# A fused attention and mixture-of-experts block: reordered first and last rounds, two more score additions by transfer

**Trace summary.** How to read it: one execution, slowest core, us unless ns; L and a number is a source line. 1 busy time by engine, 2 the same in 40 slices (tenths; PEclk the granted TensorE clock), 3 DMA queues, 4 the chain that set the end, 5 groups by cost and what they waited for, 6 DMA issues and landing times.

```text
span 604.9 us, 18890 instructions
## 1 busy us (share of the span) xinstructions
PE 479.3 (79%) x7575; PEld 365.0 (60%) x7575; DVE 549.0 (91%) x698; ACT 358.4 (59%) x860; POOL 315.4 (52%) x254
## 2 busy tenths in 40 slices
PE   1766767287998989899979879899888979789561
PEld 1445765165767667677657657667666767566341
DVE  6997999999999999979999998899999999894852
ACT  3787355166765657578637456686564747355831
POOL 4578888787788786222444522224425224443164
PEclk9998659599998989999989999999999999898975
DMA  9999916468788877665687766566767766762999
GB/s 242 275 375 326 340 47 224 97 142 185 140 197 199 165 163 152 140 123 106 132 213 168 136 142 133 115 120 127 155 143 134 165 128 129 150 119 52 286 116 140
DMA packets 86180, 100.47 MB, mean 166 GB/s; under 512 B 6544, under 2 KB 69072, under 8 KB 82256
## 3 DMA queue, kind: packets, MB, share of 16 engines
q0 software_dynamic: 25472, 48.13, 43.3%
q1 hardware_dynamic: 60528, 51.11, 29.9%
q10 hardware_dynamic: 96, 0.03, 0.0%
HBM read 44.56 MB, written 28.47 MB: 121 GB/s over the span
## 4 chain that ended last, share of the span: by engine, by line
DVE 37%; PE 28%; issue 11%; DMA 10%; ACT 7%; POOL 3%; SPq 2%; POOLq 0%; DVEq 0%; ACTq 0%
PE part_ps L991 7%; DVE EXY L1334 7%; DVE Bb L1288 7%; DVE EXY L1280 6%; DVE EXY L1322 5%; DMA z_dram<-XH 5%; PE bank L1026 5%; DVE WW L1314 4%; PE bank L1016 4%; PE bank L867 4%; DMA WW<-w_dram 3%; PE bank L1003 2%; PE bank L959 1%; DVE WW L1342 1%; DMA z_dram<-EXY 1%
## 5 line engine op out<-in xcount | busy, mean ns | idle before, releaser
L1334 DVE TENSOR_TENSOR EXY<-EXY,VW 128x2048 f32<-128x2048 f32 x64 | 145.9, 2282 | 15.6 <-ACT EXY L736 9.1
L991 PE MATMUL part_ps<-EXY,ident 32*32 32x384 f32 x4096 | 126.0, 510 | 27.6 <-DVE EXY L1334 19.3
L550 POOL DMA_INDIRECT z_dram<-XH x72 | 126.8, 1761 | 29.4 <-issue 19.8
L563 POOL DMA_DIRECT2D EXY<-Bb x29 | 27.5, 949 | 188.3 <-DVE Bb L1288 179.9
L544 POOL DMA_INDIRECT xs_dram<-XH,slot x64 | 109.0, 1703 | 19.5 <-issue 19.5
L991 PEld LDWEIGHTS part_ps<-EXY,ident 32*32 32x32 f32 x4096 | 68.0, 105 | 68.4 <-issue 23.5
L786 ACT ACTIVATE parts<-part_ps 128x1536 f32<-128x1536 f32 x32 | 46.5, 1453 | 80.2 <-PE part_ps L991 80.2
L749 ACT ACTIVATE WW<-bank,WW 128x128 f32<-128x128 f32 x288 | 82.7, 383 | 17.1 <-PE bank L1016 17.1
L1016 PE MATMUL bank<-WW 128*128 128x128 f32 x576 | 81.4, 286 | 7.6 <-DMA WW<-w_dram 4.7
L1026 PE MATMUL bank<-WW 128*128 x576 | 86.4, 296 | 0.0
L1016 PEld LDWEIGHTS bank<-WW 128*128 128x128 f32 x576 | 74.9, 202 | 10.2 <-DMA WW<-w_dram 5.9
(11 more groups left out here) (176 smaller groups left out, 639.2 us busy)
## 6 DMA issues: line engine op xcount, KB each, us to landing
EXY<-Bb POOLq DMA_DIRECT2D x29, 1024.0 KB
WW<-w_dram SPq DMA_DIRECT2D x72, 258.0 KB
xs_dram<-Bb POOLq DMA_DIRECT2D x6, 780.0 KB, 10.2
XH<-xs_dram SPq DMA_DIRECT2D x72, 65.0 KB, 2.4
z_dram<-EXY SPq DMA_DIRECT2D x8, 512.0 KB, 6.6
out<-in_L_attn_x SPq DMA_DIRECT2D x8, 512.0 KB, 11.0
EXY<-in_L_attn_x SPq DMA_DIRECT2D x7, 512.0 KB, 5.7
x_bg<-in_L_attn_x SPq DMA_DIRECT2D x6, 512.0 KB
```

Source lines behind the costliest of these rows:

```text
L550: pool.indirect_dma_start(out=z_dram, in_=ysb[:, k % NYS, :], in_offset=None, out_offset=bass.IndirectOffsetOnAxis(ap=xs[:, k % NXS, D + 1 ...
L991: ins = pe.matmul(part_ps[cols, i, 0:3 * N], ident[rows, rows], triple(n)[rows, :, key * N:(key + 1) * N], start=(g == 0), stop=(g == H // ...
L1334: ins = dve.tensor_tensor(view(triple(n)[:, ev_at(n) + d, :]), view(triple(n)[:, e_at(n), :]), keys(VW[:, m, d, 0, p0:p0 + HP, :]), ALU.mult)
```

**Starting point.**

| what | value |
|---|---|
| median of 3 runs | 607.41 us (606.64 to 611.38) |
| the profiled execution's own time | 606.72 us |
| its span | 604.9 us |
| VectorE (DVE) busy | 549.0 us, 91% |
| TensorE (PE) busy | 479.3 us, 79% |
| ScalarE (ACT) busy | 358.4 us, 59% |
| GpSimd (POOL) busy | 315.4 us, 52% |
| VectorE idle before a value product (L1334), ended by the exponential (L736) | 9.1 us in 5 waits, the longest 3.2 us |

**Computes.**

```python
def attn(x, w_qkvw, w_out):            # 16 heads, head size 2
    q, k, v, w = ...                   # splits of x @ w_qkvw
    attn = softmax(q @ k.T * 2 ** -0.5)
    return (attn @ v) * w @ w_out

def ffn(x, ...):                       # 8 experts, one for each token
    feats = x.reshape(-1, 128)
    expert = argmax(feats @ centroids.T, axis=1)
    alpha = sigmoid(sum(feats * centroids[expert], -1))
    ys = ...                           # xs + relu(layernorm(xs) @ W1.T + b1) @ W2.T + b2
    y = ys[expert]
    return alpha * y + (1 - alpha) * feats

xn = layernorm(x)
out = x + attn(xn, w_qkvw, w_out) * silu(ffn(xn, ...))
```

**Patch.** The maxima of the second half of the tokens (`route_max(1)`) are taken before the wait for the stores of `xn`. The sums of tiles 1 and 2 are made by transfers, which GpSimd starts ahead of its scatters 11 and 20, and the first rounds' work is put in another order. In each round the subtraction comes before both value products. One feed-forward tile goes from round 28 to round 10, and in round 28 the sums come one tile earlier. In the last rounds the exponential comes ahead of a copy, more gates and products are taken in round 30, 31 or both, and the last six units are added to `x` on VectorE and stored plainly by SyncE's queue; their `x` is loaded into the room of `QK` and `Bb`.

```diff
-FFN = [0] * FFN_AT + [2, 3, 3, 3, 3, 4] + [2, 2, 2, 2, 3, 3, 2, 4] * 2 + [2, 2, 3, 3, 4]
+FFN = [0] * FFN_AT + [2, 3, 3, 3, 3, 4] + [2, 2, 3, 2, 3, 3, 2, 4] + [2, 2, 2, 2, 3, 3, 2, 4] + [2, 2, 3, 3, 3]
-DVE_ADDS = 3
+DVE_ADDS = 1
+EARLY_ADDS = {11: 1, 20: 2}
-GATES = {NS - 3: 3, NS - 2: 6, NS - 1: 5}
-PRODUCTS = {NS - 2: 2, NS - 1: 6}
+GATES = {NS - 3: 3, NS - 2: 9, NS - 1: 2}
+PRODUCTS = {NS - 2: 2, NS - 1: 8}
+WHOLE = 10
...
-    return (0, 0, 1) if step_uses(n) else (0, 0, 2)
+    return (0, 0, 1) if step_uses(n) or n == NS - 4 else (0, 0, 2)
...
+            sp.wait_ge(prod_ready, NS)
+            sp.wait_ge(added, 16 * (NS - DVE_ADDS))
+            for u in range(WHOLE, NU):
+                sp.dma_start(x_home[u - WHOLE].rearrange("p (k d) -> p k d", d=D), fin_rows(xf, u)).then_inc(xl_in, 16)
             for n in range(NYS):
                 sp.wait_ge(y_out[n], 16 * (FT // NYS))
...
-            sp.wait_ge(prod_ready, NS)
-            sp.dma_start(x_last.rearrange("p (k d) -> p k d", d=D), fin_rows(xf, NU - 1)).then_inc(xl_in, 16)
             sp.wait_ge(x_out, 16 * NG)
-            sp.wait_ge(res_ready, NU)
-            sp.dma_start(fin_rows(outf, NU - 1), z_home[NU - 1].rearrange("p (k d) -> p k d", d=D)).then_inc(last_out, 16)
+            for u in range(WHOLE, NU):
+                home = z_home[u] if u == NU - 1 else proj_home[u]
+                sp.wait_ge(res_ready, u + 1)
+                sp.dma_start(fin_rows(outf, u), home.rearrange("p (k d) -> p k d", d=D)).then_inc(last_out, 16)
...
             for t in range(SCATTER_FIRST):
+                if t in EARLY_ADDS:
+                    add_score(EARLY_ADDS[t])
                 scatter(t)
...
-                if n < NS - DVE_ADDS:
-                    add_score(n + DVE_ADDS)
+                if n + 3 < NS:
+                    add_score(n + 3)
...
-            for u in range(NU - 1):
+            for u in range(WHOLE):
                 add_res(u)
...
-            exp(1)
             for u in range(E, 2 * E):
                 evac_w(u)
+            exp(1)
...
+                    if 1 <= n < NS - 1:
+                        exp(n + 1)
                     if alone is not None:
                         evac("one_oT", alone, 0, next_bank("one_oT", alone, 0))
-                    if 1 <= n < NS - 1:
-                        exp(n + 1)
...
+            route_max(1)
             dve.wait_ge(xhat_pool, NG)
             for n in range(NXN):
                 dve.wait_ge(xn_out[n], 16 * ((NG + NXN - 1 - n) // NXN))
-            for n in range(2):
-                if n:
-                    product_a(n, n)
-                else:
-                    dve.wait_ge(zeroed, 16 * (FT // FILL))
-                product_b(n, n)
-                add_on_vector(n)
-                if n == 0:
-                    route_max(1)
-                else:
-                    route_ahead(1)
-                halved = None
-                for half in (SZ // 2, SZ // 4, SZ // 8, SZ // 16):
-                    halved = halve(n, half, halved)
-                subtract(n, halved)
+            dve.wait_ge(zeroed, 16 * (FT // FILL))
+            product_b(0, 0)
+            add_on_vector(0)
+            halve_and_subtract(0)
+            product_a(1, 1)
+            product_b(1, 1)
+            route_ahead(1)
+            exp_v(0, 0)
+            exp_v(0, 1)
             route_second()
...
-            exp_v(0, 0)
-            exp_v(0, 1)
             product_a(2, 2)
             product_b(2, 2)
-            add_on_vector(2)
+            halve_and_subtract(1)
...
+                if u < WHOLE:
+                    ins.then_inc(res_ready, 1)
+                else:
+                    own.step(dve, ins)
+                    dve.wait_ge(xl_in, 16 * (NU - WHOLE))
+                    dve.tensor_tensor(home, home, x_home[u - WHOLE], ALU.add).then_inc(res_ready, 1)
...
                 if up:
                     halved = halve(n + 2, SZ // 16, halved)
+                    subtract(n + 2, halved)
                 if n + 1 < NS:
                     exp_v(n + 1, 0)
-                if up:
-                    subtract(n + 2, halved)
-                if n + 1 < NS:
                     exp_v(n + 1, 1)
```

More of the change, by code:

```diff
@@ L358, in program @@
         z_home += [xnT[:, u * NF:(u + 1) * NF] for u in range(NI)]
-        x_last = QK[:, :, :, :, :, :].rearrange("p a b c r h -> p (a b c r h)")[:, 0:NF]
+        x_home = [QK[:, :, :, :, :, :].rearrange("p a b c r h -> p (a b c r h)")[:, n * NF:(n + 1) * NF] for n in range(4)]
+        x_home += [Bb[:, n * NF:(n + 1) * NF] for n in range(4)]
         def tok_of(b):
@@ L469, in _ @@
                 sp.dma_start(z_home[u].rearrange("p (k d) -> p k d", d=D), fin_rows(z_dram, u)).then_inc(z_in[u], 16)
-            sp.wait_ge(prod_ready, NS)
-            sp.dma_start(x_last.rearrange("p (k d) -> p k d", d=D), fin_rows(xf, NU - 1)).then_inc(xl_in, 16)
             sp.wait_ge(x_out, 16 * NG)
-            sp.wait_ge(res_ready, NU)
-            sp.dma_start(fin_rows(outf, NU - 1), z_home[NU - 1].rearrange("p (k d) -> p k d", d=D)).then_inc(last_out, 16)
-            sp.wait_ge(last_out, 16)
-            sp.wait_ge(res_out, 16 * (NU - 1))
+            for u in range(WHOLE, NU):
+                home = z_home[u] if u == NU - 1 else proj_home[u]
+                sp.wait_ge(res_ready, u + 1)
+                sp.dma_start(fin_rows(outf, u), home.rearrange("p (k d) -> p k d", d=D)).then_inc(last_out, 16)
+            sp.wait_ge(last_out, 16 * (NU - WHOLE))
+            sp.wait_ge(res_out, 16 * WHOLE)
         @block.gpsimd
@@ L1360, in result, with halve_and_subtract @@
                                   VW[:, q // 2, :, 1, HP * (q % 2):HP * (q % 2) + HP, :], ALU.mult).then_inc(f_ready, 1)
-            dve.wait_ge(xhat_pool, NG)
-            for n in range(NXN):
-                dve.wait_ge(xn_out[n], 16 * ((NG + NXN - 1 - n) // NXN))
-            for n in range(2):
-                if n:
-                    product_a(n, n)
-                else:
-                    dve.wait_ge(zeroed, 16 * (FT // FILL))
-                product_b(n, n)
-                add_on_vector(n)
-                if n == 0:
-                    route_max(1)
-                else:
-                    route_ahead(1)
+            def halve_and_subtract(n):
                 halved = None
@@ L1379, in _ @@
                 subtract(n, halved)
+            route_max(1)
+            dve.wait_ge(xhat_pool, NG)
+            for n in range(NXN):
+                dve.wait_ge(xn_out[n], 16 * ((NG + NXN - 1 - n) // NXN))
+            dve.wait_ge(zeroed, 16 * (FT // FILL))
[7 more added lines that the diff above has]
+            exp_v(0, 1)
             route_second()
@@ L1384, in _ @@
             dve.tensor_tensor(w1v[:, :, F:], out_ps[:, 0:E * FC].rearrange("p (e c) -> p e c", e=E),
-                      b1T.rearrange("p (e c) -> p e c", e=E), ALU.add).then_inc(w1_ready, 1)
-            exp_v(0, 0)
-            exp_v(0, 1)
+                              b1T.rearrange("p (e c) -> p e c", e=E), ALU.add).then_inc(w1_ready, 1)
             product_a(2, 2)
             product_b(2, 2)
-            add_on_vector(2)
+            halve_and_subtract(1)
             def product(u):
@@ L1397, in product @@
                     dve.wait_ge(proj_ps, u + 1)
[L1398 to L1401, removed]
+                    home = z_home[u]
+                    z = home.rearrange("p (g d) -> p g d", g=4)
+                    ins = dve.tensor_tensor(z, z, part_ps[:, :, 0:D], ALU.mult)
                 else:
                     dve.wait_ge(proj_ready, u + 1)
-                    dve.tensor_tensor(proj_home[u], proj_home[u], z_home[u], ALU.mult).then_inc(res_ready, 1)
+                    home = proj_home[u]
+                    ins = dve.tensor_tensor(home, home, z_home[u], ALU.mult)
+                if u < WHOLE:
[4 more added lines that the diff above has]
+                    dve.tensor_tensor(home, home, x_home[u - WHOLE], ALU.add).then_inc(res_ready, 1)
             dve.wait_ge(b2_ready, 48)
```

**Forecast.** VectorE, busy 91% of the span, was taken to bound the kernel. Start 1, middle 3, last rounds 2.5 and stores 3 sum to 9.5 us off 607.4: 598 us predicted, range 591 to 604.

**Outcome.** The edit saved 3.3% of the run time.

The kernel after takes 587.14 us (median of 4, 584.28 to 591.75) against 607.02 us for the kernel before beside it: a ratio of 0.967, with a 95% interval of 0.959 to 0.976. Run again on another occasion, between two experiments, it took 590.68 us against 610.56, a ratio of 0.969 (0.961 to 0.977). The ratios leave out executions that fell in a slower state, so they are not always the quotient of the medians. The profiled execution of the kernel after was its slowest, 591.75 us with a span of 589.8, so its trace shows 15.1 us of the gain; the trace of the second occasion (span 588.8) shows 16.1.

What follows compares the result with a forecast made beforehand.

Steps and rivals of the forecast that it cites:

- the term for the last rounds: Last four rounds: the 4.93 us wait shortens by some 2.5, the 3.03 us wait goes; half survives the gates, 2.5 us.
- the 3.03 us wait: VectorE's wait before the first value product of the round after 28; claimed to go with the earlier exponential.
- the stores' term: End of the kernel: GpSimd's accumulating stores issue 2.7 us past VectorE's last sum; plain stores end with it, 3 us less.
- The middle: Each round: the subtraction, now ahead of the first value product, fills VectorE's wait for the exponential; counted at 3 us.
- The start: Before and in the first rounds: 6.8 us less VectorE work, only 1 us counted because GpSimd's transfers set the pace.
- The way to a slower kernel: Two added transfers hold GpSimd's queue back in rounds 0 to 8, about 4 us; tail sums cost 5: 612 us; slower 0.05.

**Why the forecast had the direction and missed the size.**

**The main cause of the measured gain** is the feed-forward tile that moved from round 28 to round 10, and with it a stop of TensorE that no longer stands in VectorE's way. With the tile put back, and the sums of round 28 at their old place, the kernel took 602.4 us, 0.990 of the kernel before, where the kernel after stands at 0.967 and 0.969: some two thirds of its 19.9 us. With the tile alone put back it took 598.9 us, 8.4 us more than the kernel after by the ratios, some two fifths. From the last `Bb` product to the end of the span the traces of these two are alike, 67.7 us, where five traces with the tile in round 10 and the stores as after took 60.2 to 62.9; so what the earlier sums add to the tile is open. With the sums alone put back, VectorE reached the reciprocal of round 28 as early as in three kernels that had both, 14.5 us after the last `Bb` product, without a wait; their place shows only while the tile is in round 28 (19.4 us with both put back, 17.5 with the tile alone).

**The step that failed** is the term for the last rounds, which was mis-sized. The forecast let the 4.93 us wait ahead of the reciprocal of round 28 shorten by 2.5 us, let the 3.03 us wait go, and then cut the sum to 2.5 us, half of it, because the gates would take the rest. Measured, from the last `Bb` product to VectorE's last operation the time went from 63.0 to 57.5 and 58.3 us, although VectorE makes five more sums there; with GpSimd's accumulating stores back, and so without the five sums, it was 53.7 us, 9.3 less than before. With the tile alone put back it was 65.0 us, where six traces with the tile in round 10 and the five sums took 57.5 to 60.2: the tile is worth 4.8 to 7.5 us in this stretch. Together with the stores' term the end was counted at 5.5 us and measured at 13.1 and 12.2 in the two traces; that is where the forecast was short.

Two things were mis-sized in that term. First, the 4.93 us wait was not for a tile's work that could be halved. With the tile alone put back, TensorE takes 11.4 us from the start of round 28's sums to the last matmul that VectorE waits for, and 6.8 us in the kernel after, for the same matmuls but one. A stop of 2.55 us after the 107th of the 128 sums makes the larger part of the difference, and slower matmuls behind it most of the rest: the granted clock, 1.00 before and during the stop, was 0.62 over the next 4.5 us, a mean of its two levels (1.2 and 2.4 GHz), and eight matmuls took 1.92 us in place of 1.16. The sums that VectorE needs are done 17.45 us after the last `Bb` product with the tile (545.96 less 528.51) and 10.1 us without (539.67 less 529.57), and VectorE itself needs 13.8 us to get there. So the wait does not shrink, it is gone, with 3.7 us to spare. The stop stands after the 107th of these matmuls in all four traces with four tiles in round 28 and in none with three, and it ends 1.2 to 1.3 us after a packet of the DMA queue that the profile calls `q8 instruction` has landed, as 90 of 91 such stops in the traces end 1.2 to 1.6 us after one: TensorE waits for its next instructions. In the kernel after, such a stop stands in round 29, 2.08 us long in one trace and 2.35 in the other, and VectorE waits 1.92 and 0.97 us at its next reciprocal; with the accumulating stores put back none stood there, and VectorE did not wait. The forecast did not reckon with these stops, so that the move took one out of VectorE's way was luck; how much of the 8.4 us is the place of the stop and how much the tile's own work, no run separates.

Second, the gates did not eat the gain. A wait of 2.96 us for the exponential behind them is still there after (560.76), longer than the 1.58 us of before, but VectorE came to the reciprocal of round 28 5.6 us earlier, counted from the last `Bb` product, and 5.5 us of that were left at its last operation (4.7 in the second trace). The loads of `z` moved up as well: they were issued from 24.5 us behind the last `Bb` product before, from 19.4 after, and from 25.8 with the tile put back. The 3.03 us wait did go, as forecast, yet not to the end's good by itself: with only the tile and the sums put back it was gone, and the time from the last `Bb` product to VectorE's last operation was 65.0 us all the same.

**The middle** was counted at 3 us, by the subtraction that fills the waits for the exponential, with a part returning as a wait for TensorE. That much was right: with the subtraction alone put back, VectorE's waits for the exponential between the fifth and the last `Bb` product came to 10.4 us, against 4.0 and 4.2 after, and its waits for the results of TensorE's sums to 0.8, against 2.4 and 3.3. What the forecast put at nothing is the price of the place: 0.12 us in each round, 14.88 in place of 14.76, as the subtraction now directly follows the halving that it reads. Over 27 rounds that is 3.2 us, and it takes most of the gain back: the stretch was 410.2 us with the subtraction put back, against 408.6 and 409.7 after. So the 3.6 and 2.6 us by which the stretch shrank from the kernel before agree with the forecast's number by luck, and what made them is not shown. In the six traces that have the tile and the subtraction as after, the stretch ranged from 408.6 to 411.9 us, and the 412.2 and 411.9 us with the tile put back can hardly be told from that.

**The start** was counted at 1 us in place of the 6.8 us of work that leaves VectorE, since the transfers by GpSimd set the pace. That was right: in the nine traces with the new start VectorE waits 4.5 to 7.7 us ahead of its fourth `Bb` product for a transfer to land, 7.65 in the trace after, for one issued at 98.14 us. From the first to the fifth product these traces took 58.5 us on average, and the two with the old start 59.7 and 59.8.

**The stores** were counted at 3 us, and the sign of that can't be told from the times. The forecast took only the 2.7 us by which GpSimd issued longer than VectorE worked, and not the time to land: the tail behind VectorE's last operation fell by 7.5 us, from 10.3 to 2.7, since a plain store lands in 2.3 to 3.7 us in the kernel after and an accumulating one of the same 256 KB in 8.4. And the five sums that VectorE makes in exchange, which the sum of the forecast put at nothing, stand on the path that sets the end and cost 3.8 and 4.6 us of it (57.5 and 58.3 against 53.7 us). With the accumulating stores of units 10 to 14 put back the kernel took 593.6 us, 0.970 of the kernel before, the same as the kernel after. The Trainium skill, on its page "DMA: Bandwidth & Descriptors", in "Rules for kernel authors", says of an accumulating DMA that it "reads its destination and writes it later". The longer landing is in keeping with that, though no run shows the reading by itself. The Trainium skill, on its page "Trainium Kernel Development and Optimization", says under "Key Constraints" that transfers issued from SyncE, ScalarE and GpSimd run on the same DMA engines, and that issuing from several of them saves only issue time. The trace agrees, as the same plain stores started by GpSimd landed in 2.7 us.

**The way to a slower kernel** that was named, GpSimd's queue held back through rounds 0 to 8 and 5 us for the tail's sums, did not set the time: the fifth `Bb` product began 1.6 us later in the one trace of after and 1.3 us earlier in the other, and the sums' price was covered by the shorter tail. Its 612 us is not the sum of its terms either: 4 and 5 us on 607.4 make 616.

What is left of the gain, some 6 us by the tile and the sums put back together and some 11.5 by the tile alone, lies with the stores, the gates and products, the exponential and the start. The stores and the start, each put back alone, and the exponential, put back together with the tile, the sums and the subtraction, changed the ratio by less than its interval; the gates and products were not tried.

**What to carry to other kernels.**

Near the end of a pipeline, take the profile's last long wait and look at the engine that ends it: what it still has to do, and whether it stands still in between. Work that can be done in an earlier round may free more than its own duration, since every later step stands behind it. But moved work can also move a stop for instructions, out of the way as here or into it, so compare the same matmuls in both traces before the gain is put down to the work. A saving on the busiest engine at the start is worth little where the next product waits for a transfer. An operation put directly behind the one whose output it reads has its price in each round, 0.12 us here: keep an independent one between them, unless the wait that it would fill is longer.

**What the runs showed of the hardware that was not expected.**

TensorE stops for up to 4.4 us at a time without a releaser in the timeline. Of 91 such stops of 1 us or more in eleven traces, 90 ended 1.19 to 1.61 us after a 16 KB packet of the DMA queue `q8 instruction` had landed. One stood at the same instruction in every kernel with four feed-forward tiles in round 28: after the 107th of 128 matmuls, in four of four. Behind it, with that tile alone put back, the granted clock was 0.62 over 4.5 us, and eight matmuls took 1.92 in place of 1.16 us.

An accumulating store of 256 KB took 8.4 us to land and 1.3 us to issue in the kernel after (6.7 to 9.6 us to land by groups in the kernel before), a plain one from the same engine 2.7 and 0.75 us. A plain store beside accumulating ones took 6.8 us in the kernel before.

From the start of a 128x128 halving, VectorE started a subtraction that reads its output 0.32 us later, and a product that does not read it 0.20 us later.
